# Projecting z directly behind x of its chunk, with silu reading z from its PSUM bank

## The chip, the cores and the metric

The kernel runs as one program on all 8 cores of one Trainium2 chip. Each core computes one of the 8 sequences, and no core waits for another. The metric is the device time in microseconds of the slowest core. Five engines work side by side on a core, each through its own instructions in order: TensorE (PE; its weight loads are listed as PEld), VectorE (DVE), ScalarE (ACT), GpSimd (POOL) and SyncE (SP), which issues nearly all DMA transfers. Engines wait for each other on semaphores.

## The reference

One layer of a Mamba block, then a small routed feed-forward block. Per sequence of 1024 tokens with 128 features:

```
h  = layernorm(x)
xz = h @ in_proj_w.T            # 128 -> 2 x 256
x, z = split(xz)
x  = silu(causal_conv4(x) + conv_b)
dt, B, C = split(x @ x_proj_w.T)
dt = softplus(dt @ dt_proj_w.T + dt_proj_b)
h_t = exp(dt_t*A) * h_(t-1) + dt_t*x_t*B_t     # 256 channels x 16 states
y  = (h_t . C_t) + x * D
out = (y * silu(z)) @ out_proj_w.T + residual
x1  = layernorm(x + out)
# then: mix of three neighbouring tokens, 9 small paths, argmax of scores
# picks one path for each token, residual, two layernorms
```

All of it is float32 but a few selection matrices.

## The kernel before

**Tiling.** The 1024 tokens are cut into five chunks of 156, 248, 248, 248 and 124 tokens (`CH`). For each chunk the 256 channels are two blocks k of 128, and the 16 states of a channel are worked off in groups, so that a chunk is eight units s of the recurrence (`W = 8`, 40 units in all). Per unit: ACT computes the decays exp(dt*A) into one of two PSUM tiles `dec` (`decays`, four activations), DVE or POOL multiplies dt*u by B (`product_with_b`), DVE runs the scan (`scan`), POOL multiplies the states by C into `yc` (`times_c`), and PE adds these up in `by_bank` (`sum_states`). DVE then multiplies y by silu(z) in place (`gate`, twice a chunk), PE projects out (`project_out`), and the feed-forward work of the chunk follows while the next chunk's units run.

**Ahead of a chunk's units** its inputs are made: PE transposes normalised tokens (`transpose_tokens`), ACT copies them to `ht` (`copy_transposed`), PE convolves and projects x (`project_xa`, `project_xb`: eight matmuls), ACT applies silu (`silu_x`), PE projects dt, B and C together (`project_dbl`), ACT copies them to `xd` (`copy_dbl`), PE projects dt (`project_dt`), and ACT, DVE and POOL form softplus(dt) and dt*u (`softplus_parts` on ACT, `softplus_small` on DVE, `softplus_sum` on POOL). SP writes dt, dt*u, B and C to DRAM and reads them back replicated over partitions (`dt_rep`, `du_rep`, `bc_rep`).

**z.** PE projects z of the chunk with two matmuls (`project_z`, L533) into bank 0. ACT copies it from the bank to `zs` (`copy_z`, L836) and, in a later window, applies silu in place in `zs` (`silu_z`, L840), raising `z_ready`, for which `gate` waits. Chunk 0's z goes into bank 1 and is read by silu straight from the bank (L981).

**Windows of silu.** ACT has one table of functions loaded at a time. `silus(q)` (L968) loads the table with silu and tanh, does what is due there (tanh and a copy for the feed-forward part, silu of x, silu of z), and loads the table with exp and ln again. There is one such window ahead of each of the chunks 1 to 4 (its silu of x) and one for the tanh of the feed-forward part of each of the chunks 1 to 3 (chunk 4's is apart, L1028); `z_window` puts silu of z into the first window after its copy.

**Order.** Every engine runs through half steps q, two for each unit, and at each q does the named jobs whose number fits: `before(c, name)` counts back from the first half step of chunk c (table `BEFORE`), `past(c, name)` counts from the first half step after it (tables `PAST` for chunks 0 to 2, `NEAR` for chunk 3, `LAST` for chunk 4). These numbers are written by hand; so are the PSUM banks (`BANK`, `LASTBANK`) and the list of jobs before the loop (`PROLOGUE`). PE takes a bank (`take`) only when the job that held it before has been read out, which it learns from `bank_free`. Banks 0 and 1 serve everything outside the recurrence until the last scan; x and z use bank 0, the transposes bank 1, and dbl and dt bank 1.

## Time and profile before

| | us |
|---|---|
| median of 3 runs | 192.62 |
| lowest, highest | 192.14, 192.87 |
| the profiled execution, device time | 193.9 |
| its span on the slowest core (core 0), first to last instruction | 191.8 |
| spans of the 8 cores | 186.5 to 191.8 |

The profiled execution took 1.28 us longer than the median of the runs, and 2.1 us of its time lie outside the span. A page of the profile gives the engines' busy time, the chain of work that ended last (each step followed back to what released it), and groups of instructions with the idle time ahead of them. The timeline gives, for each instruction or run of alike ones, its start and length, and in brackets how long its engine stood idle before it and who ended that wait. An idle engine costs time only if others wait for it in turn.

### The profile page before, as it was taken

Reading aid. Unit: us, or ns where it says so; the run is one execution under the profiler, and the core shown is the slowest. Engines: PE = TensorE matmul, PEld = TensorE weight load, DVE = VectorE, ACT = ScalarE, POOL = GpSimd, SP = SyncE. Lnnn points to the kernel's source line nnn. Section 1 sums busy time; section 2 is a strip of 40 time slices with the busy share of each in tenths; the row PEclk is TensorE's granted clock in tenths of the full one; section 3 lists DMA queues with packets and bytes.
Section 4 is the critical chain, followed back from the end, with each engine's and each line's share of the span. In section 5 each row is a group of like instructions: output and inputs, shape, how many; then the busy total and the mean of one; then the engine's idle time right before and its main releaser. Section 6 shows DMA issues by size and latency. Waiting matters only on the chain.

```text
span 191.8 us, 2646 instructions; the slowest of 8 cores (186.5 to 191.8 us)
## 1 busy us (share of the span) xinstructions
PE 148.6 (77%) x766; PEld 92.2 (48%) x766; DVE 149.6 (78%) x254; ACT 129.9 (68%) x315; POOL 129.5 (68%) x106
## 2 busy tenths in 40 slices
PE   6866979798455799747898744999978998869740
PEld 2335956475341366343446422765342576529620
DVE  4387798976799999399996779997997499982533
ACT  4345878896967584986679794146988067954942
POOL 0347235995889999979999997959987638410000
PEclk9999995658856557865578675588865585855875
DMA  4605381499857970265980011572000000000100
GB/s 72 194 0 137 90 209 52 114 172 214 194 139 184 185 189 0 75 91 124 215 195 1 3 47 37 94 127 44 0 0 0 3 0 27 2 3 2 41 27 14
DMA packets 10000, 15.91 MB, mean 83 GB/s; under 512 B 2561, under 2 KB 7297, under 8 KB 9986
## 3 DMA queue, kind: packets, MB, share of 16 engines
q1 hardware_dynamic: 9986, 15.75, 36.9%
q8 instruction: 6, 0.10, 0.2%
q14 instruction: 8, 0.07, 0.2%
HBM read 13.15 MB, written 2.59 MB: 82 GB/s over the span
## 4 chain that ended last, share of the span: by engine, by line
PE 29%; ACT 20%; DVE 18%; issue 11%; POOL 11%; DMA 6%; SPq 3%; DVEq 0%; POOLq 0%; ACTq 0%
DVE st L1257 7%; ACT dec L902 6%; PE bank L509 5%; POOL yc L1087 4%; DMA bc_rep<-bc_rows 4%; PE by_bank L603 4%; POOL st L1066 4%; PE bank L621 3%; DMA head<-in_head 2%; ACT L972 2%; DVE sp_t L1180 2%; ACT L985 2%; PE bank L549 2%; PE bank L617 2%; SPq L443 2%
## 5 line engine op out<-in xcount | busy, mean ns | idle before, releaser
L1257 DVE TENSOR_TENSOR_SCAN st<-dec,st 128x996 f32<-128x996 f32 (+2 forms) x40 | 73.9, 1858 | 10.1 <-ACT dec L902 10.0
L1087 POOL TENSOR_TENSOR yc<-st,bc_rep 128x992 f32<-128x992 f32 (+2 forms) x39 | 70.5, 1814 | 15.6 <-DVE st L1257 15.5
L902 ACT ACTIVATE dec<-dt_rep,head 128x248 f32<-128x248 f32 (+2 forms) x156 | 58.7, 421 | 11.1 <-DVE st L1257 11.1
L1066 POOL TENSOR_TENSOR st<-du_rep,bc_rep 128x992 f32<-128x992 f32 (+2 forms) x18 | 35.5, 1974 | 0.6 <-DMA bc_rep<-bc_rows 0.6
L603 PE MATMUL by_bank<-yc,mid 128*32 128x248 f32 (+2 forms) x320 | 30.0, 466 | 1.5 <-POOL yc L1087 1.5
L1240 DVE TENSOR_TENSOR st<-du_rep,by_bank 128x992 f32<-128x992 f32 (+2 forms) x18 | 18.1, 1004 | 2.8 <-DMA du_rep<-du_rows 2.8
L509 PE MATMUL bank<-ht,wcx 128*128 128x248 f32 (+1 forms) x64 | 18.3, 458 | 0.0
L509 PEld LDWEIGHTS bank<-ht,wcx 128*128 128x128 f32 x64 | 14.9, 258 | 3.7 <-issue 1.5
L603 PEld LDWEIGHTS by_bank<-yc,mid 128*32 128x32 f32 x320 | 8.7, 130 | 14.4 <-issue 7.6
L911 ACT ACTIVATE rs<-mv,eps 128x2 f32<-128x2 f32 (+2 forms) x14 | 4.1, 291 | 15.9 <-DVE mv L1278 10.4
L621 PE MATMUL bank<-tail,zs 128*128 128x128 f32 (+1 forms) x36 | 9.4, 403 | 3.5 <-DVE zs L1265 3.5
L648 PE MATMUL bank<-xm,tail 128*128 128x256 f32 (+3 forms) x18 | 7.9, 550 | 3.6 <-ACT u L826 1.9
L617 PE MATMUL bank<-xt,ident 128*128 128x128 f32 (+1 forms) x18 | 4.8, 407 | 6.7 <-DVE hid L1314 2.5
L621 PEld LDWEIGHTS bank<-tail,zs 128*128 128x128 f32 (+1 forms) x36 | 6.4, 244 | 6.2 <-DVE zs L1265 4.0
L985 ACT ACT_TABLE_LOAD x7 | 9.0, 1283 | 0.1
L972 ACT ACT_TABLE_LOAD x7 | 9.0, 1283 | 0.1
L640 PE MATMUL bank<-x1t,diag_mix 128*128 128x256 f32 (+1 forms) x18 | 8.0, 600 | 0.0
L549 PE MATMUL bank<-u,mid 128*96 128x248 f32 (+2 forms) x20 | 6.1, 447 | 2.3 <-ACT u L819 1.4
L587 PE MATMUL by_bank<-xd,mid 32*128 32x248 f32 (+2 forms) x20 | 6.8, 477 | 1.2 <-DVE st L1240 1.2
L1151 POOL TENSOR_TENSOR x1b<-x,tail 128x384 f32<-128x384 f32 (+2 forms) x3 | 2.2, 726 | 8.2 <-DVE x L1285 6.9
L617 PEld LDWEIGHTS bank<-xt,ident 128*128 128x128 f32 (+1 forms) x18 | 3.0, 234 | 9.7 <-DVE hid L1314 4.1
L538 PE MATMUL bank<-ht,head 128*128 128x248 f32 (+2 forms) x20 | 7.5, 523 | 0.0
(182 smaller groups left out, 267.8 us busy)
## 6 DMA issues: line engine op xcount, KB each, us to landing
dt_rep<-dt_rows SPq DMA_DIRECT2D x24, 124.0 KB, 4.3
du_rep<-du_rows SPq DMA_DIRECT2D x24, 124.0 KB, 4.8
bc_rep<-bc_rows SPq DMA_DIRECT2D x12, 186.0 KB, 4.5
tail<-in_tail SPq DMA_DIRECT2D x1, 800.0 KB, 5.1
dt_rows<-dtv SPq DMA_DIRECT2D x6, 124.0 KB, 1.8
du_rows<-duv SPq DMA_DIRECT2D x6, 124.0 KB, 1.8
bc_rep<-bc_rows SPq DMA_DIRECT2D x4, 156.0 KB, 3.4
dt_rep<-dt_rows SPq DMA_DIRECT2D x8, 62.0 KB, 3.3
```

Source lines behind the costliest of these rows:

```text
L509: last = mm(cols, wcx[:, i, k * P:(k + 1) * P], ht[:, START[c] + i:START[c + 1] + i], start=i == 0, stop=i == DC - 1)
L549: last = mm(bank[0:DR + 2 * DS, 0:CH[c]], xpw[:, k, :], u[:, k, tok(c)], start=k == 0, stop=k == BLK - 1)
L603: last = mm(y_bank[DW * j:DW * j + DW, 0:CH[c]], ssum[:, :], products_of(s)[:, j, :], start=False, stop=n == NG - 1)
L617: mm(cols[0:rows, i, :], ident2[:, 0:rows], xt[:, t, :], start=i == 0, stop=False)
L621: last = mm(cols[0:rows, i, :], g[:, k, t * P:t * P + rows], wo[:, k, :], start=False, stop=k == BLK - 1 and i == 0)
L902: last = activate(cols[:, j, 1:], times[:, j, :], ACT.Exp, scale=a_cols[:, J * k + j, n:n + 1])
L972: table("silu_and_others")
L985: table("natural_log_exp_and_others")
L1066: tt(segments(s)[:, :, 1:], replicas(du_rep, c)[:, :, k, :], bc_of(c)[:, 0, n, :].unsqueeze(1).broadcast_to([P, J, CH[c]]), ALU.mult).then ...
L1087: tt(products_of(s), segments(s)[:, :, 1:], bc_of(c)[:, 1, n, :].unsqueeze(1).broadcast_to([P, J, CH[c]]), ALU.mult).then_inc(cmul_done, 1)
L1240: tt(segments(s)[:, :, 1:], replicas(du_rep, c)[:, :, k, :], b_bank[:, i * CH[c]:(i + 1) * CH[c]].unsqueeze(1).broadcast_to([P, J, CH[c]]) ...
L1257: nc.vector.tensor_tensor_scan(states, dec[s % 2][:, 0:size], states, 0.0, ALU.mult, ALU.add).then_inc(scan_done, 1)
```

## The change

Three things are changed. First, `copy_z` is gone, `silu_z` reads the bank where PE left z and frees it, and the semaphore `z_ready` and `gate`'s wait for it are gone. Second, `project_z` moves from 13 to 20 half steps ahead of its chunk, so that it stands one half step behind `project_xb`, and silu of z lands in the window of silu of x of the same chunk. It still uses bank 0, as x does. Third, a number of other places and banks in the tables are different: the transposes move to bank 0 and one half step earlier, `project_b` one earlier, the feed-forward jobs by a step or a few (most of them in the last chunk), and `MIXW`, `FIRST_B` and `NORM0` by one or two. As one line of the file is gone ahead of the engines' code, line numbers in the changed kernel are one lower on PE, 5 lower on most of ACT and 7 or 9 lower on POOL and DVE.

```diff
-BEFORE = dict(TRANSPOSE=-24, PROJ_XA=-21, PROJ_XB=-21, SILU=-19, PROJ_DBL=-19, ...
-              PROJ_Z=-13, PROJ_B=-7, XD=-19, PARTS=-17, Z_ACT=-12, TR_ACT=-24)
+BEFORE = dict(TRANSPOSE=-25, PROJ_XA=-21, PROJ_XB=-21, SILU=-19, PROJ_DBL=-19, ...
+              PROJ_Z=-20, PROJ_B=-8, XD=-19, PARTS=-17, Z_ACT=-21, TR_ACT=-23)
...
-LAST = dict(X1B=9, ... ROOT1=1, NORM1=6, X1T=14, TABLE=14, HB=15, HA=19, ... ROOT3=36, ...
+LAST = dict(X1B=9, ... ROOT1=3, NORM1=4, X1T=6, TABLE=12, HB=12, HA=17, ... ROOT3=43, ...
...
-LASTBANK = dict(out=6, HB=5, HA0=5, scores=2, choice=2, MA0=4, MB=2, Y=3)
-BANK = dict(transpose=1, x=0, dbl=1, dt=1, z=0, ...
+LASTBANK = dict(out=2, HB=2, HA0=2, scores=4, choice=6, MA0=4, MB=2, Y=5)
+BANK = dict(transpose=0, x=0, dbl=1, dt=1, z=0, ...
...
-            def copy_z(c):
-                act.wait_ge(*full("z", c))
-                activate(zs[:, :, tok(c)], halves(bank_of("z", c), CH[c]), ACT.Copy).then_inc(free_sem("z", c), 1)
-
             def silu_z(c):
-                act.wait_ge(*freed("z", c))
-                activate(zs[:, :, tok(c)], zs[:, :, tok(c)], ACT.Silu).then_inc(z_ready, 1)
+                act.wait_ge(*full("z", c))
+                activate(zs[:, :, tok(c)], halves(bank_of("z", c), CH[c]), ACT.Silu).then_inc(free_sem("z", c), 1)
...
-                    if c > 0 and q == before(c, "Z_ACT"):
-                        copy_z(c)
...
                 dve.wait_ge(*freed("z", c))
-                if c > 0:
-                    dve.wait_ge(z_ready, c)
```

**PE at the start.** `L509` is the convolution of chunk 1 in bank 0, `L538` projects z (156 columns: chunk 0; 248 columns: chunk 1), `L549` is `project_dbl`, `L565` is `project_dt`; `bank_free0` rises when silu of x has read bank 0. Before:

```order
L509 MATMUL bank0<-ht,wcx 128x248 [waits bank_free1,wcx_ready,bank_free0]
L509 MATMUL bank0<-ht,wcx 128x248 x7
L538 MATMUL bank1<-ht,head 128x156 [waits wz_loaded,bank_free1]
L538 MATMUL bank1<-ht,head 128x156
L549 MATMUL bank1<-u,mid 96x248 [waits bank_free0,bank_free1]
L549 MATMUL bank1<-u,mid 96x248
```

and now:

```order
L508 MATMUL bank0<-ht,wcx 128x248 [waits bank_free1,wcx_ready,bank_free0]
L508 MATMUL bank0<-ht,wcx 128x248 x7
L537 MATMUL bank1<-ht,head 128x156 [waits wz_loaded,bank_free1]
L537 MATMUL bank1<-ht,head 128x156
L537 MATMUL bank0<-ht,head 128x248 [waits bank_free0]
L537 MATMUL bank0<-ht,head 128x248
L548 MATMUL bank1<-u,mid 96x248 [waits bank_free0,bank_free1]
```

z of chunk 1 now stands between z of chunk 0 and `project_dbl` of chunk 1, and waits for silu of x of chunk 1.

**ACT in the window ahead of chunk 3** (those ahead of chunks 2 and 4 change alike). `L826` is silu of x, `L842` silu of z, `L849` is `copy_dbl`, `L902` are decays. Before, where `zs<-zs` is z of chunk 2:

```order
L972 ACT_TABLE_LOAD
L826 ACTIVATE u<-bank0,head 128x248 [waits bank_full0]
L826 ACTIVATE u<-bank0,head 128x248
L842 ACTIVATE zs<-zs 128x2x248 [waits bank_free0]
L985 ACT_TABLE_LOAD
L849 ACTIVATE xd<-bank1 96x248 [waits b_full,bc_stored,bank_full1]
```

and now, where it is z of chunk 3:

```order
L967 ACT_TABLE_LOAD
L825 ACTIVATE u<-bank0,head 128x248 [waits bank_full0]
L825 ACTIVATE u<-bank0,head 128x248
L837 ACTIVATE zs<-bank0 128x2x248 [waits bank_full0]
L980 ACT_TABLE_LOAD
L844 ACTIVATE xd<-bank1 96x248 [waits b_full,bc_stored,bank_full1]
```

Silu of z now reads bank 0 and waits until PE, which for its part waits for silu of x, has filled that bank again.

**PE ahead of the convolution of chunk 3.** `L603` is `sum_states`, `L504` the transposes of tiles 6 and 7, `L587` is `project_b`. Before:

```order
L603 MATMUL by_bank<-yc,mid 32x248 [waits cmul_done]
L603 MATMUL by_bank<-yc,mid 32x248 x3
L504 MATMUL bank1<-head,hn 128x128 [waits bank_free1,hn_ready]
L504 MATMUL bank1<-head,hn 128x128
L587 MATMUL by_bank<-xd,mid 128x248 [waits dve_prod,bank_free1]
L587 MATMUL by_bank<-xd,mid 128x248
```

and now:

```order
L503 MATMUL bank0<-head,hn 128x128 [waits bank_free0,hn_ready]
L503 MATMUL bank0<-head,hn 128x128
L602 MATMUL by_bank<-yc,mid 32x248 [waits cmul_done]
L602 MATMUL by_bank<-yc,mid 32x248 x3
L586 MATMUL by_bank<-xd,mid 128x248 [waits dve_prod,bank_free1]
L586 MATMUL by_bank<-xd,mid 128x248
```

The transposes stand ahead of the sum for which PE waits, no longer behind it.

## Rows read from the trace of the kernel before

**Rows 1.** spans of the cores and their mean granted TensorE clock

```profile
core 0: 191.8 us, clock 0.708
...
core 4: 186.5 us, clock 0.811
```

**Rows 2.** the page, part 1: busy us (share of the span), instructions

```profile
PE 148.6 (77%) x766; PEld 92.2 (48%) x766; DVE 149.6 (78%) x254; ACT 129.9 (68%) x315; POOL 129.5 (68%) x106
```

**Rows 3.** a stretch: us, then busy PE, PEld, DVE, ACT, POOL, granted clock

```profile
57.00:79.00 22.00, 18.35 (x85) 10.25 (x84) 18.72 (x15) 15.06 (x34) 22.00 (x13) 0.62 0.57 130
```

**Rows 4.** timeline of DVE: start us, us, what, [idle before, who ended it]

```profile
29.69 1.47 DVE L1257 TENSOR_TENSOR_SCAN st<-dec,st 128x628 f32<-128x628 f32 x1 [0.43 <-ACT dec L902]
...
33.41 0.41 DVE L1180 SCALAR_TENSOR_TENSOR sp_t<-sp_t,sp_y 128x248 f32<-128x248 f32 x1
...
49.73 2.23 DVE L1257 TENSOR_TENSOR_SCAN st<-dec,st 128x996 f32<-128x996 f32 x1 [1.14 <-ACT dec L902]
...
79.65 2.23 DVE L1257 TENSOR_TENSOR_SCAN st<-dec,st 128x996 f32<-128x996 f32 x1 [3.37 <-ACT dec L902]
```

**Rows 5.** groups by line and shape: busy us, mean ns, idle before

```profile
L842 ACT ACTIVATE zs<-zs 128x496 f32<-128x496 f32 x3 | 1.8, 609 | 0.0
...
L838 ACT ACTIVATE zs<-bank 128x496 f32<-128x496 f32 x3 | 1.7, 567 | 0.0
```

**Rows 6.** the chain that ended last, 118 to 142 us

```profile
123.82 0.86 PE bank L538 x4
...
124.70 0.38 ACT zs L838
```

**Rows 7.** timeline of ACT, the window ahead of chunk 1

```profile
25.50 0.83 ACT L826 ACTIVATE u<-bank,head 128x248 f32<-128x248 f32 x2 [1.10 <-PE bank L509]
26.22 0.43 ACT L981 ACTIVATE zs<-bank 128x312 f32<-128x312 f32 x1
...
28.27 1.32 ACT L902 ACTIVATE dec<-dt_rep,head 128x156 f32<-128x156 f32 x4
```

**Rows 8.** two stretches, columns as in rows 3

```profile
26.70:27.95 1.25, 1.25 (x4) 0.64 (x4) 1.25 (x2) 1.25 (x1) 0.00 (x0) 0.83 0.71 234
33.20:35.20 2.00, 2.00 (x12) 1.23 (x12) 1.90 (x4) 2.00 (x8) 1.55 (x3) 0.50 0.00 0
```

**Rows 9.** timeline of PE: z of chunk 1

```profile
33.18 2.02 PE L538 MATMUL bank<-ht,head 128*128 128x248 f32 x4
```

**Rows 10.** the chain that ended last, 40 to 56 us

```profile
42.21 7.50 DMA bc_rep<-bc_rows
```

**Rows 11.** timeline of POOL, 41 to 82 us

```profile
52.05 2.51 POOL L1087 TENSOR_TENSOR yc<-st,bc_rep 128x992 f32<-128x992 f32 x1
...
81.96 2.46 POOL L1087 TENSOR_TENSOR yc<-st,bc_rep 128x992 f32<-128x992 f32 x1 [0.48 <-DVE st L1257]
```

**Rows 12.** timeline of ACT, the window ahead of chunk 3

```profile
74.97 0.83 ACT L826 ACTIVATE u<-bank,head 128x248 f32<-128x248 f32 x2 [2.46 <-PE bank L509]
75.69 0.61 ACT L842 ACTIVATE zs<-zs 128x496 f32<-128x496 f32 x1
```

**Rows 13.** timeline of PE ahead of the convolution of chunk 3

```profile
64.14 1.05 PE L603 MATMUL by_bank<-yc,mid 128*32 128x248 f32 x8 [1.36 <-POOL yc L1087]
65.13 0.69 PE L504 MATMUL bank<-head,hn 128*128 128x128 f32 x2
```

**Rows 14.** timeline of PE ahead of chunk 4

```profile
106.67 1.41 PE L648 MATMUL bank<-xm,tail 128*128 128x256 f32 x4 [1.89 <-ACT u L826]
```

**Rows 15.** timeline of DVE, 79 to 142 us

```profile
113.74 3.85 DVE L1180 SCALAR_TENSOR_TENSOR sp_t<-sp_t,sp_y 128x248 f32<-128x248 f32 x1
...
126.32 0.73 DVE L1285 TENSOR_SCALAR x<-bank,mv,rs 128x128 f32<-128x128 f32 x2 [0.37 <-ACT rs L913]
...
132.30 2.23 DVE L1257 TENSOR_TENSOR_SCAN st<-dec,st 128x996 f32<-128x996 f32 x1 [1.04 <-ACT dec L902]
```

**Rows 16.** timeline of ACT near the end

```profile
183.92 0.27 ACT L952 ACTIVATE oh_t<-dec 9x128 bf16<-9x128 f32 x1 [0.39 <-PE dec L686]
```

More of the change, by code:

```diff
@@ L54 @@
 TAIL = dict(wo=BLK * DM, w1=PATHS * PW + PW, w2=3 * DM, gamma=DM, beta=DM, pathsel=3 * P)
-BEFORE = dict(TRANSPOSE=-24, PROJ_XA=-21, PROJ_XB=-21, SILU=-19, PROJ_DBL=-19, PROJ_DT=-18, SOFT=-15, POOL_SOFT=-13,
-              PROJ_Z=-13, PROJ_B=-7, XD=-19, PARTS=-17, Z_ACT=-12, TR_ACT=-24)
-PAST = dict(X1B=7, GATE0=-5, GATE1=2, OUT0=2, OUT=2, STAT1=5, ROOT1=5, NORM1=6, X1T=4, MIX=6, HB=11, HA=13,
-            HA_ACT=14, SCORES=13, CHOOSE=14, CHOICE=15, CHOICE8=16, KEEP=17, DVE_KEEP=18, SECOND0=20, SECOND=20,
-            STAT2=24, ROOT2=25, NORM2=26, ROOT3=37, NORM3=39, OUT3=38, X1T_ACT=6, MIX_ACT=9)
@@ L72 @@
-FIRST_B = 4
-NORM0 = 1
+BEFORE = dict(TRANSPOSE=-25, PROJ_XA=-21, PROJ_XB=-21, SILU=-19, PROJ_DBL=-19, PROJ_DT=-18, SOFT=-15, POOL_SOFT=-13,
+              PROJ_Z=-20, PROJ_B=-8, XD=-19, PARTS=-17, Z_ACT=-21, TR_ACT=-23)
+PAST = dict(X1B=7, GATE0=-5, GATE1=2, OUT0=2, OUT=2, STAT1=5, ROOT1=5, NORM1=6, X1T=4, MIX=6, HB=11, HA=14,
+            HA_ACT=14, SCORES=12, CHOOSE=14, CHOICE=15, CHOICE8=15, KEEP=16, DVE_KEEP=18, SECOND0=20, SECOND=20,
+            STAT2=24, ROOT2=25, NORM2=26, ROOT3=32, NORM3=39, OUT3=37, X1T_ACT=6, MIX_ACT=9)
@@ new lines @@
+NEAR = dict(X1B=10, GATE0=-6, GATE1=2, OUT0=2, OUT=3, STAT1=3, ROOT1=4, NORM1=7, X1T=5, MIX=10, HB=11, HA=12,
+            HA_ACT=12, SCORES=13, CHOOSE=14, CHOICE=14, CHOICE8=14, KEEP=16, DVE_KEEP=17, SECOND0=19, SECOND=21,
+            STAT2=23, ROOT2=26, NORM2=24, ROOT3=32, NORM3=30, OUT3=33, X1T_ACT=6, MIX_ACT=10)
+LAST = dict(X1B=9, GATE0=-7, GATE1=2, OUT0=2, OUT=2, STAT1=3, ROOT1=3, NORM1=4, X1T=6, TABLE=12, HB=12, HA=17,
+            HA_ACT=25, SCORES=14, CHOOSE=13, CHOICE=18, CHOICE8=27, KEEP=20, DVE_KEEP=16, SECOND0=11, SECOND=43,
+            STAT2=19, ROOT2=31, NORM2=29, ROOT3=43, NORM3=34, OUT3=29, X1T_ACT=8)
@@ L75 @@
+FIRST_B = 2
+NORM0 = 2
 LATE = 4
 STEPS = UNITS + 1 + max(*LAST.values(), max(NEAR.values()) - 2 * W) // 2
-LASTBANK = dict(out=6, HB=5, HA0=5, scores=2, choice=2, MA0=4, MB=2, Y=3)
-BANK = dict(transpose=1, x=0, dbl=1, dt=1, z=0, out=1, x1t=1, mix=1, HB=1, HA0=0, HA1=1, scores=1, choice=0, MA0=1,
+LASTBANK = dict(out=2, HB=2, HA0=2, scores=4, choice=6, MA0=4, MB=2, Y=5)
+BANK = dict(transpose=0, x=0, dbl=1, dt=1, z=0, out=1, x1t=1, mix=1, HB=1, HA0=0, HA1=1, scores=1, choice=0, MA0=1,
             MA1=1, MB=0, Y=0)
-MIXW = 46
+MIXW = 47
@@ L294, in build @@
         u_ready = sem("u_ready")
-        z_ready = sem("z_ready")
         sp_exp = sem("sp_exp")
@@ L834, in norm3, with silu_z @@
                 last.then_inc(out_ready, 1)
-            def copy_z(c):
+            def silu_z(c):
                 act.wait_ge(*full("z", c))
-                activate(zs[:, :, tok(c)], halves(bank_of("z", c), CH[c]), ACT.Copy).then_inc(free_sem("z", c), 1)
-            def silu_z(c):
-                act.wait_ge(*freed("z", c))
-                activate(zs[:, :, tok(c)], zs[:, :, tok(c)], ACT.Silu).then_inc(z_ready, 1)
+                activate(zs[:, :, tok(c)], halves(bank_of("z", c), CH[c]), ACT.Silu).then_inc(free_sem("z", c), 1)
             def copy_dbl(c):
```

6 lines of the change are left out of this document (removed).

## The prediction, made before the changed kernel ran

> **What bounds the kernel now.** I read the spans of the cores, the engines' busy time, the chain that ended last, and then each place of the change on the timelines. Core 0 sets the time; a faster core shows a higher granted clock [rows 1]. No engine is full over the span: DVE is busy for 78% of it, PE 77%, ACT and POOL 68% [rows 2]. So the bound moves. From 57 to 79 us POOL is busy without a gap [rows 3], and the timeline has it nearly so up to 117 us. Ahead of that the kernel is a row of hand-overs: softplus of dt, SP's transfers, and ACT's decays, for which DVE's scan waits just behind each window of silu [rows 4]. After 118 us PE and DVE take turns. So an edit's worth depends on whether it lies in a silu window, where ACT is late, or in ACT's open work, where it waits for DVE's scans and has time to spare.
>
> **The change, part by part.** I work out the span of the profiled execution on core 0, 191.8 us.
>
> *Removed.* Four copies of z: three of 0.567 us [rows 5] and one of 0.38 us [rows 6]. What silu costs from the bank is not in the trace for this shape; bounds are the copy from the bank (0.567) and silu in place (0.609) [rows 5], and I take 0.6. The copies of chunks 1 to 3 lie in ACT's open work and are worth nothing; chunk 4's lies on the chain and is costed below. The dropped wait of `gate` costs nothing either way: z is ready long before y.
>
> *Window ahead of chunk 1.* In the trace silu of x ends at 26.33 (25.50 + 0.83, which overlaps a little), silu of chunk 0's z at 26.65, and behind a table load and `copy_dbl` the decays begin at 28.27 [rows 7]. Now PE may fill bank 0 only from 26.33 on. z of 248 columns takes four passes: 2.02 us [rows 9] where the granted clock is 0.50, the lower level; four passes of `project_dbl` with as many columns take 1.25 us where it is 0.83 [rows 8]. That second stretch is this very place, so I take 1.25. z ends at 27.6, silu of z at 28.2 instead of 26.65: ACT comes 1.5 us later. `project_dbl`, queued behind z on PE, ends at 28.85, before ACT's next table load does, and adds nothing. Who waits: DVE waited 0.43 us for these decays already [rows 4]. The same ACT queue holds softplus of chunk 1, from which the delay goes to POOL, to SP, and to the replicated B and C, through whose transfer (7.50 us from 42.21) the chain goes [rows 10] to POOL's product, the first thing it does for the next chunk. **+1.5.**
>
> *Window ahead of chunk 2.* Silu of z, directly behind silu of x before, now waits for z's 1.25 us. DVE's scan at 49.73 waited 1.14 us for decays and ends at 51.96 [rows 4]; POOL's `yc` of that unit begins at 52.05, right behind POOL's own product [rows 11]. There is no slack on core 0. **+1.2** (0 if the transfers on another core leave that much slack, 1.3).
>
> *Window ahead of chunk 3.* Silu of x ends at 75.80 and silu of z at 76.30 [rows 12]. PE has a sum to finish first (to about 76.0), so z ends at 77.3 and its silu at 77.9: +1.5. DVE waited 3.37 us for the decays behind it [rows 4] and POOL 0.48 us for the scan [rows 11], so it counts. Against it: ACT waited 2.46 us for the convolution [rows 12], which runs in a queue of PE without a gap from 64.14. The transposes, 0.6 us of that queue, now stand ahead of the sum before which PE was idle for 1.36 us [rows 13]. **+0.9.**
>
> *Window ahead of chunk 4.* Silu of chunk 3's z leaves the tanh window in front (-0.6). z has half the columns here; at the same clock that is 0.65 to 0.9 us with 0.4 us of silu behind it. The hidden projection, 1.41 us of PE [rows 14], now stands behind z, `project_dbl` and a sum, so its copy on ACT is late and the decays end 0.3 us later than before. But POOL is full up to 117.3 us, and DVE's softplus step of 3.85 us ends just behind it, at 117.6 [rows 15]. **0.**
>
> *Behind the out projection of chunk 2 (120 to 135 us).* z of chunk 4 took 0.86 us of PE on the chain and its copy 0.38 us of ACT behind that [rows 6]. Both go. Next late: DVE's own product, as DVE waited only 0.37 us for the root at 126.32; later the 0.86 us come off PE's queue to the transposes of x1, for which ACT holds back decays, and DVE waited 1.04 us for these [rows 15]. **-0.9** (-0.4 to -1.0).
>
> *The end.* DVE now works out chunk 4's choice ahead of the means for chunk 3's last norm, while it waits for ACT's root. ACT still has to normalise two tiles before it copies the choice; it waited 0.39 us for PE there [rows 16], and only that goes. The other moves in the last chunk leave the order around the long waits as it was. **-0.4** (-1.0 to +0.3).
>
> *Other moves* (`FIRST_B`, `NORM0`, `MIXW`, a step here and there) shift work between places where nobody waits: 0, give or take 0.3.
>
> Sum: 1.5 + 1.2 + 0.9 + 0 - 0.9 - 0.4 = **+2.3 us**, a span of 194.1. The profiled execution of 193.9 us would be one of 196.2; the same difference on the median of 192.62 gives **194.9**.
>
> **The rivals.**
>
> *A softplus step slips free (faster).* DVE's step of 3.85 us at 113.74 [rows 15] ends just behind an instruction of POOL, and the same step on as many columns took 0.41 us at 33.41 [rows 4]. The change moves this step against POOL's instructions. If it finds a gap, DVE is free up to 3.4 us sooner, and it is DVE's next work for which the projection at 118.8 waits: 2.3 - 3.4 = -1.1, or 191.5. It decides if the step begins before POOL's next product does. Against it: POOL has no gap there.
>
> The Trainium skill, GPSIMD Engine Reference, Specifications, says that POOL shares its SBUF interfaces with VectorE and contends with DVE instructions of two SBUF inputs; the row agrees in kind, and by that rule the steps of the other chunks can be lengthened as well as freed.
>
> *The delays grow (slower still).* z at the lower clock costs 2.02 instead of 1.25 us three times [rows 8, 9], or another softplus step falls behind a product of POOL (about 2 us): 197.1. Against it: in the trace the stretch behind silu of x has the upper clock.
>
> *The delays are hidden (no change).* The second and third window lose their 1.25 us of z in waits that end elsewhere (the transfers, the convolution), as the slack differs from core to core, and the slowest core need not be core 0. Left are 1.5 - 0.6 - 0.4, about +0.5: 193.1. Against it: the waits of rows 4 are for ACT.
>
> **How the numbers follow.** The forecast with its bounds (193.6 to 196.3) has 0.60, slower still 0.08, no change 0.18, faster 0.14. About 0.5%, or 0.96 us, is what a measurement of this kernel can tell from no change. Slower by more than that: 0.60 + 0.08, less 0.02 for the forecast's lower edge, is 0.66; within it 0.19; faster 0.15. The range, 191.8 to 196.6, leaves out most of the slower rival and most of the faster one.
>
> **What would show it.** Right: in ACT's timeline an idle time of about 1.2 us before silu of z, ended by PE, in the windows ahead of chunks 1, 2 and 3; decays at about 29.8 instead of 28.27; POOL's first `yc` of chunk 1 at about 54.8 instead of 52.05; the scan at 79.65 about 3.5 us later; no stop of ACT at the place of 124.70. Wrong: z's four passes well under 1 us; POOL's `yc` at 52.05 less than a microsecond later; or the scan at 79.65 in its old place.

## The result and the profile after

| | before | after |
|---|---|---|
| median of the runs, us | 192.62 | 197.56 |
| lowest, highest | 192.14, 192.87 | 197.38, 197.61 |
| the profiled execution, device time | 193.9 | 197.38 |
| its spans, core by core | 186.5 to 191.8 | 193.0 to 195.4 |

The changed kernel is slower: ratio 1.0259, 95% interval 1.0219 to 1.0299, which is 4.94 us. The forecast was +2.3 us, 194.9, and its range ended at 196.6. The direction was right, the size was not. Executions of a program on all 8 cores fall into a faster or a slower state here: ratios and intervals in this text compare only those in the faster one, while medians take in all.

The page after (of core 3, the slowest now), against [rows 2] (of core 0), and three of the cores, against [rows 1]:

```profile
PE 139.0 (71%) x766; PEld 87.1 (45%) x766; DVE 148.9 (76%) x254; ACT 128.9 (66%) x311; POOL 129.0 (66%) x106
```

```profile
core 0: 194.1 us, clock 0.756
...
core 3: 195.4 us, clock 0.779
core 4: 195.1 us, clock 0.703
```

No engine does more work. Core 0, on which the prediction was worked out, went from 191.8 to 194.1: +2.3, the number of the forecast. But before it was one of two slow cores (the other six had 186.5 to 189.3); now all eight lie within 2.4 us. The other six lost more, and that is what the forecast lacks.

**Where it is lost.** To see that, I take the start of one named instruction in both traces, as the median over the 8 cores of the profiled execution. "Saved states 12" is POOL's copy of the states behind unit 12, and so on.

| | before | after | later by |
|---|---|---|---|
| saved states 4 (behind the first window) | 36.47 | 38.09 | 1.6 |
| saved states 12 (behind the second) | 64.00 | 67.22 | 3.2 |
| saved states 20 (behind the third) | 93.95 | 97.67 | 3.7 |
| saved states 24 (the fourth) | 110.56 | 114.25 | 3.7 |
| saved states 32 (behind the out projection of chunk 2) | 144.00 | 146.75 | 2.75 |
| DVE's scan of unit 32 | 144.79 | 148.43 | 3.6 |
| PE begins the second part of the out projection of chunk 3 | 148.44 | 153.22 | 4.8 |
| DVE's first statistics of its result | 150.45 | 156.24 | 5.8 |
| the end of DVE's last instruction | 186.89 | 192.00 | 5.1 |

So 2.75 us come from the windows and what is regained behind them, and 3 more within 10 us around the out projection of chunk 3. These medians carry scatter: four of the experiments below (e8, e10, e12, e13) run the same program as the kernel before up to silu of x of chunk 2, and it ends at 44.5, 46.0, 45.7 and 45.1 in them and at 45.8 in the kernel before. Half a microsecond in such a median says nothing; distances between two instructions of one execution say more.

**The windows.** I show core 3, the slowest now and next to the fastest before, so that it shows more than the median loss: 8.4 us, of which 2.2 are there before its first window (its silu of x begins at 24.67 before and 26.92 now; over the 8 cores the median of this start hardly moved, 25.59 and 25.66). ACT (silu of z is L837, silu of x L825); the first two lines are the first window, the next two the second, then the third and fourth:

```profile
28.94 0.58 ACT L837 ACTIVATE zs<-bank 128x496 f32<-128x496 f32 x1 [0.87 <-PE bank L537]
...
31.11 1.32 ACT L897 ACTIVATE dec<-dt_rep,head 128x156 f32<-128x156 f32 x4
...
48.73 0.82 ACT L825 ACTIVATE u<-bank,head 128x248 f32<-128x248 f32 x2 [3.54 <-PE bank L508]
50.74 0.58 ACT L837 ACTIVATE zs<-bank 128x496 f32<-128x496 f32 x1 [1.20 <-PE bank L537]
...
79.69 0.58 ACT L837 ACTIVATE zs<-bank 128x496 f32<-128x496 f32 x1 [1.19 <-PE bank L537]
...
111.89 0.38 ACT L837 ACTIVATE zs<-bank 128x248 f32<-128x248 f32 x1 [0.80 <-PE bank L537]
```

The stop in front of each silu of z is there: 1.2 us in the second and third window, 0.87 in the first, where silu of chunk 0's z fills the rest, and 0.8 in the fourth (up to 1.3 on other cores). Silu from the bank takes 0.58 (I had taken 0.6). Behind the second window DVE and POOL wait in turn, where [rows 4] and [rows 11] had 1.14 us and nothing:

```profile
54.77 2.23 DVE L1250 TENSOR_TENSOR_SCAN st<-dec,st 128x996 f32<-128x996 f32 x1 [3.10 <-ACT dec L897]
```

```profile
57.08 2.46 POOL L1080 TENSOR_TENSOR yc<-st,bc_rep 128x992 f32<-128x992 f32 x1 [2.63 <-DVE st L1250]
```

In front of silu of x of chunk 2 ACT waited 1.02 us on this core before (1.0 to 2.3 over the cores) and waits 3.54 now (2.1 to 3.7): the convolution of chunk 2 comes late.

```profile
42.95 0.83 ACT L826 ACTIVATE u<-bank,head 128x248 f32<-128x248 f32 x2 [1.02 <-PE bank L509]
```

PE on core 3, before and after:

```profile
36.23 1.07 PE L587 MATMUL by_bank<-xd,mid 32*128 32x248 f32 x4 [3.20 <-DVE st L1240]
37.23 0.47 PE L603 MATMUL by_bank<-yc,mid 128*32 128x156 f32 x8
37.63 5.27 PE L509 MATMUL bank<-ht,wcx 128*128 128x248 f32 x16
```

```profile
39.93 1.99 PE L586 MATMUL by_bank<-xd,mid 32*128 32x248 f32 x4 [3.85 <-DVE st L1233]
41.84 0.75 PE L602 MATMUL by_bank<-yc,mid 128*32 128x156 f32 x8
42.52 6.17 PE L508 MATMUL bank<-ht,wcx 128*128 128x248 f32 x16
```

The same work takes 6.8 us before and 8.9 after: PE waits in both (3.20 and 3.85 us), but in the second it comes out of the wait at 1.2 GHz (four matmuls in 1.99 us, 1.07 before). The change made this the rule: before, four of the eight cores came out of this wait at the upper clock; now six come out at the lower one, and on the other two the clock falls within 0.4 us. The Trainium skill (TensorE: Matmul & The Clock Gate, HAM oscillation) tells of this pattern, a wait of PE after which the next piece of work starts at the lower clock. The trace agrees where the clock fell within the wait, as on core 3 now (at 37.5, in a wait from 36.1 to 39.9); on core 3 before, it fell at 37.6, 1.4 us after the wait had ended.

**The out projection of chunk 3.** ACT (`hid` is the copy of the hidden projection), before and after, then DVE (first line before) and PE after, all on core 3:

```profile
141.52 0.58 ACT L945 ACTIVATE hid<-bank,head 128x384 f32<-128x384 f32 x1 [1.28 <-PE bank L648]
```

```profile
147.73 0.58 ACT L940 ACTIVATE hid<-bank,head 128x384 f32<-128x384 f32 x1 [1.85 <-PE bank L647]
149.01 0.58 ACT L940 ACTIVATE hid<-bank,head 128x384 f32<-128x384 f32 x1 [0.70 <-PE bank L647]
```

```profile
142.77 1.20 DVE L1257 TENSOR_TENSOR_SCAN st<-dec,st 128x500 f32<-128x500 f32 x1 [0.28 <-ACT dec L902]
...
150.27 1.20 DVE L1250 TENSOR_TENSOR_SCAN st<-dec,st 128x500 f32<-128x500 f32 x1 [1.33 <-ACT dec L897]
...
157.40 0.68 DVE L1265 BATCH_NORM_STATS2 bn<-bank 128x6 f32<-128x128 f32 x3 [2.62 <-PE bank L620]
```

```profile
145.06 1.05 PE L602 MATMUL by_bank<-yc,mid 128*32 128x248 f32 x8 [0.90 <-POOL yc L1080]
146.05 2.93 PE L647 MATMUL bank<-xm,tail 128*128 128x384 f32 x4
...
153.05 1.32 PE L616 MATMUL bank<-xt,ident 128*128 128x128 f32 x6
154.17 3.20 PE L620 MATMUL bank<-tail,zs 128*4 128x128 f32 x12
```

and PE before, on core 3 and then on core 0:

```profile
145.57 1.02 PE L617 MATMUL bank<-xt,ident 128*128 128x128 f32 x6
146.43 1.98 PE L621 MATMUL bank<-tail,zs 128*4 128x128 f32 x12
```

```profile
149.40 1.74 PE L617 MATMUL bank<-xt,ident 128*128 128x128 f32 x6
150.94 2.73 PE L621 MATMUL bank<-tail,zs 128*4 128x128 f32 x12
```

Two things. The hidden projection of chunk 2 (L647) stands behind a sum that waits for POOL, since `HA`, its half step in the table `PAST`, went from 13 to 14, one of the small moves that the shortened diff leaves out: ACT waits 1.85 and 0.70 us for its halves, where it had waited 0 and 1.28, and the decays behind it hold up the scan for 1.33 (0.28 before). And the out projection, for which DVE waits, takes 4.3 us instead of 2.8. Core 0 had that length already before, and core 1 too; after, all eight cores have it (4.05 to 4.99). The granted clock (third number from the end) says why; two stretches of core 3 after, then one before:

```profile
150.00:153.00 3.00, 1.56 (x14) 0.43 (x11) 2.30 (x4) 2.93 (x12) 3.00 (x4) 0.98 0.00 0
153.00:157.40 4.40, 4.40 (x24) 2.88 (x20) 1.78 (x3) 1.55 (x6) 2.35 (x3) 0.61 0.02 4
```

```profile
145.50:148.40 2.90, 2.90 (x24) 2.10 (x20) 1.80 (x3) 0.53 (x2) 2.90 (x3) 1.00 0.03 6
```

Now the clock rises at 150 and falls again at 153.5, behind pauses of PE of 0.57 and 0.86 us. Before, on this core, it fell at 136.6, rose at 143.4 and stayed up until 153.7.

### The profile page after: what moved, and what is told of

The parts are those of the page before. It is cut to its first block, busy times and chain, and to the rows that moved or that the text cites. A ratio compares the mean times of both kernels' runs of the same rounds, so it can differ in the third digit from the quotient of the medians.

```text
span 195.4 us, 2642 instructions; the slowest of 8 cores (193.0 to 195.4 us)
## 1 busy us (share of the span) xinstructions
PE 139.0 (71%) x766; PEld 87.1 (45%) x766; DVE 148.9 (76%) x254; ACT 128.9 (66%) x311; POOL 129.0 (66%) x106
## 4 chain that ended last, share of the span: by engine, by line
PE 35%; DVE 23%; ACT 19%; issue 10%; POOL 9%; DMA 2%; DVEq 0%; SPq 0%; POOLq 0%; ACTq 0%
DVE st L1250 10%; PE bank L508 7%; ACT dec L897 7%; POOL yc L1080 5%; PE by_bank L602 4%; PE bank L620 3%; POOL st L1059 3%; PE bank L647 3%; DVE sp_t L1173 2%; PE bank L537 2%; PE by_bank L586 2%; DVE st L1233 2%; ACT L967 2%; DMA convr<-in_convw 2%; ACT L980 2%
## 5 line engine op out<-in xcount | busy, mean ns | idle before, releaser
L602 PE MATMUL by_bank<-yc,mid 128*32 128x248 f32 (+2 forms) x320 | 26.6, 415 | 4.7 <-POOL yc L1080 3.6
L508 PE MATMUL bank<-ht,wcx 128*128 128x248 f32 (+1 forms) x64 | 16.8, 427 | 0.0
L508 PEld LDWEIGHTS bank<-ht,wcx 128*128 128x128 f32 x64 | 13.8, 240 | 3.5 <-issue 1.6
L602 PEld LDWEIGHTS by_bank<-yc,mid 128*32 128x32 f32 x320 | 7.5, 119 | 15.1 <-POOL yc L1080 6.9
L620 PE MATMUL bank<-tail,zs 128*128 128x128 f32 (+1 forms) x36 | 9.9, 418 | 4.6 <-DVE zs L1256 4.6
L616 PE MATMUL bank<-xt,ident 128*128 128x128 f32 (+1 forms) x18 | 4.2, 364 | 6.9 <-DVE hid L1305 2.8
L647 PE MATMUL bank<-xm,tail 128*128 128x256 f32 (+3 forms) x18 | 8.4, 589 | 0.6 <-ACT xm L921 0.6
L629 PE MATMUL bank<-head,x 128*128 128x128 f32 x8 | 2.4, 370 | 8.6 <-DVE x L1276 7.3
L1173 DVE SCALAR_TENSOR_TENSOR sp_t<-sp_t,sp_y 128x248 f32<-128x248 f32 (+1 forms) x5 | 8.5, 1696 | 0.0
L599 PE MATMUL by_bank<-u,diag_d 128*128 128x248 f32 (+2 forms) x20 | 6.8, 428 | 0.6 <-DVE zs L1256 0.6
L586 PEld LDWEIGHTS by_bank<-xd,mid 32*128 32x128 f32 x20 | 4.1, 238 | 6.8 <-issue 5.6
```

The lines of the kernel that those rows point to most:

```text
L508: last = mm(cols, wcx[:, i, k * P:(k + 1) * P], ht[:, START[c] + i:START[c + 1] + i], start=i == 0, stop=i == DC - 1)
L586: last = mm(b_bank[:, i * CH[c]:(i + 1) * CH[c]], bsel[DR:DR + 2 * DS, i, :], xd[DR:DR + 2 * DS, c % 2, 0:CH[c]], start=True, stop=True)
L602: last = mm(y_bank[DW * j:DW * j + DW, 0:CH[c]], ssum[:, :], products_of(s)[:, j, :], start=False, stop=n == NG - 1)
L620: last = mm(cols[0:rows, i, :], g[:, k, t * P:t * P + rows], wo[:, k, :], start=False, stop=k == BLK - 1 and i == 0)
L647: return mm(dst, w1[:, cols], mixed_of(c), start=True, stop=True)
```

## The experiments

Each of e1 to e16 was compared with the kernel before on the same chip and at the same time; its medians there were 191.8 to 192.1. The first line is compared with the 192.62 above.

| run | median, us | ratio, 95% interval |
|---|---|---|
| the change | 197.56 | 1.0219 to 1.0299 |
| e1, z alone | 198.51 | 1.0291 to 1.0361 |
| e2, the rest alone | 195.93 | 1.0177 to 1.0260 |
| e3, the change with `HA=13` | 195.47 | 1.0137 to 1.0211 |
| e4, the change with the last chunk's tables as before | 196.90 | 1.0229 to 1.0296 |
| e5, e3 with z in bank 1 | 195.41 | 1.0147 to 1.0220 |
| e6, e3 with half a convolution twice | 198.86 | 1.0304 to 1.0402 |
| e7, e3 with half the convolution early | 198.59 | 1.0311 to 1.0388 |
| e8, z in bank 1, chunk 1 kept | 194.95 | 1.0125 to 1.0199 |
| e9, e8 with the other tables | 195.05 | 1.0080 to 1.0194 |
| e10, e8 with fillers in the hidden projection | 193.67 | 1.0059 to 1.0132 |
| e11, z of chunk 1 alone | 195.05 | 1.0083 to 1.0201 |
| e12, e8 with z of chunk 4 kept too | 195.41 | 1.0116 to 1.0215 |
| e13, e10 with fillers in the masks | 194.10 | 1.0094 to 1.0150 |
| e14, e13 with fillers in the transposes | 193.87 | 1.0061 to 1.0126 |
| e15, e3 with fillers in the transposes | 194.22 | none: two comparable executions |
| e16, the kernel before with these fillers | 191.54 | 0.9978 to 1.0021 |

### The change taken apart: e1 to e4

e1 is the kernel before with

```diff
-              PROJ_Z=-13, ... Z_ACT=-12
+              PROJ_Z=-20, ... Z_ACT=-21
```

and `copy_z` and `z_ready` gone; e2 has every other number of the change.

> The kernel before with the z part of the change alone: z projected 20 half steps ahead of its chunk, silu reads the bank, no copy; every other number and bank in the tables as before. Theory (two sources: the three windows cost about 3.6 us up to chunk 4 and 0.9 come back behind the out projection of chunk 2, the other 2.4 us of the measured +4.9 come from the moved steps at the end): about +2.7, or +3.3 since the transposes stay behind the sum, 195.3 to 195.9. Rival (the loss at the end follows from the later z too, as everything there then starts at another moment against POOL and the clock): 197 to 198. Second rival (the windows are hidden, the tables cost all): 192.6 to 193.5.

> The changed kernel's tables with z as before (projected 13 half steps ahead, copied by ACT, silu in place in the next window). Theory (two sources): the windows cost nothing here, the moved steps at the end about +2.4, less 0.6 for the earlier transposes: 194.4 to 195.0. Rival (the end's loss follows from z): 192.0 to 193.0.

Measured: +6.3 (by the ratio) and +3.9. The parts don't add up, so neither theory of two sources stands as worded: e1 is 0.3 beyond its first rival (197 to 198), and e2 is above both of its cases. e1 has the saved states 12 later by 3.0, those of unit 32 by 3.9, and the first statistics of chunk 3 by 6.3: its out projection runs at 1.2 GHz on seven of eight cores, with `HA` at 13. So the z part alone can put it there too. e2 has a loss of its own that the change hasn't: its transposes wait in bank 0 for ACT's copy of z (5.16 us of PE), a copy that the change removes. It says little of the change.

```diff
-PAST = dict(... HA=14, ...
+PAST = dict(... HA=13, ...
```

> The changed kernel with the hidden projection of the feed-forward part of chunks 0 to 2 back one half step earlier (13 half steps past the chunk, not 14), so that it no longer stands behind a sum on PE. In the changed kernel's trace ACT waits 1.85 and 0.70 us for it and DVE's scan of unit 32 waits 1.33 us for decays. Theory: about -0.9 against the changed kernel, 196.7. If the lower granted clock of the out projection of chunk 3 follows from these stops too: -2 to -3, 194.5 to 195.6. Rival (the stop is hidden, the loss lies in the last chunk's tables): 197.3 to 197.6.

Measured: 195.47, the expected case with the clock. The line of PE on core 3 is that of before again:

```profile
151.79 1.02 PE L616 MATMUL bank<-xt,ident 128*128 128x128 f32 x6
152.65 1.98 PE L620 MATMUL bank<-tail,zs 128*4 128x128 f32 x12
```

and so is the clock over it, where the change had 0.61:

```profile
153.00:156.00 3.00, 3.00 (x28) 2.35 (x28) 1.82 (x8) 0.94 (x3) 2.00 (x2) 1.00 0.00 0
```

From the saved states 32 to the first statistics it takes 6.45 us in the kernel before, 9.49 in the change and 6.68 in e3: 2.8 of the 3.0 us are gone, on seven of eight cores (core 7 still has the projection at 1.2 GHz). The last instruction comes 2.2 us earlier than in the change. That is what one half step of one job on PE cost.

```diff
-LAST, LASTBANK of the changed kernel
+LAST, LASTBANK of the kernel before
```

> The changed kernel with the two tables of the last chunk (steps and banks of its out projection and feed-forward part) as before. Theory: the choice of chunk 4, which the change made 1.7 us earlier, is lost again, and what stands between it and the end gives 1.4 us back: 197.3 to 198.0. Rival (the last chunk's tables hold the loss at the end): 195.0 to 196.0, about -2 against the changed kernel.

Measured: 196.90, a ratio of 1.0263 against 1.0259 for the change, the same. The time is below the expected 197.3 because the kernel before was 0.6 faster beside it as well. The last chunk's tables hold no loss, and no gain either.

### The stops for z: e5, e8, e11

```diff
+   bank of z: 1 if c > 1 else 0
```

> The kernel of e3 with z of chunks 2 to 4 projected into bank 1, not bank 0: PE then need not wait until silu of x has read bank 0, and silu of z stands behind silu of x without a stop; z of chunk 1 stays in bank 0. Theory of the prediction (the wait of ACT for z's four passes sets each window, 1.2 us in the second, 0.9 to 1.5 in the third, part of them in the fourth): about -2 against e3, 193.0 to 193.9. Rival (the delay comes from the convolution, which now runs at the lower clock and comes late, and the stop for z is covered by waits behind it): within 0.5 of e3, 195.0 to 196.0.

Measured: as e3. But the edit took away little of the stop, as a sum stands between silu of x and z in PE's queue; ACT on core 3:

```profile
48.37 0.58 ACT L837 ACTIVATE zs<-bank 128x496 f32<-128x496 f32 x1 [0.87 <-PE bank L537]
```

instead of 1.19. The saved states 12 came 0.5 earlier, which is no more than the scatter. The run can't tell what the stop is worth.

```diff
+   z of chunks 2 to 4: PROJ_Z=-20, Z_ACT=-21, bank 1, no copy
    z of chunk 1: PROJ_Z=-13, Z_ACT=-12, bank 0, copied
```

> The kernel before, all its other numbers and banks kept, with z of chunks 2 to 4 projected 20 half steps ahead into bank 1 (free there), read by silu without a copy in the window of silu of x; z of chunk 1 keeps its place and its copy. The same edit as the change with neither of its two waits (z for silu of x, the first window). Theory (the stops for z are what the z part costs, 6.5 us measured in e1): 191.5 to 192.5, as the kernel before, less 0.9 behind the out projection of chunk 2 if that gain is real. Rival (z's work on PE ahead of dbl, and its absence further on, where it kept the clock up, cost the same without the stops): 195 to 198.

Measured: +3.0, but little of it in the windows. The saved states 12, 20 and 32 come at 63.66, 94.42 and 143.78 against 64.00, 93.95 and 144.00. There is no stop in the first window and 0.37 us in the second, and nothing is lost there. In the third the stop is still 1.18 us long, as a sum of PE stands in front of z; from the saved states 12 to 20 it costs 0.8, which is regained behind the out projection of chunk 2. So this kernel isn't free of stops. What is left of the loss lies around the out projection of chunk 3 (4.9 us from DVE's last product to its statistics, 3.1 before).

```diff
-   z of chunk 1: 9 half steps ahead of its chunk, copied
+   z of chunk 1: 16 half steps ahead, silu reads the bank
```

> The kernel before with z of chunk 1 alone moved behind silu of x and read from the bank; z of the other chunks is projected, copied and activated as before. The prediction's term for the first window: +1.5. Theory now: +1.2 in the window, and 1 to 1.5 more in the convolution of chunk 2, which PE then reaches later and at 1.2 GHz for longer, since it has nothing to do in the place that z of chunk 1 had: +2.2 to +2.8 by the saved states of unit 12 (measured on the traces), and 194.5 to 195.5 in time. Rival (the first window costs its 1.2 to 1.5 and no more, the later windows cost the rest): 193.2 to 193.6.

Measured: 195.05, inside the theory's range, but by luck. Silu of x of chunk 2 ends 1.2 later and the saved states 12 come 0.9 later. This execution began its first window 0.5 earlier; counted from the end of silu of x of chunk 1, it is 1.45 for the decays of the first window, 1.75 for silu of x of chunk 2 and 1.4 for the saved states 12, not 2.2 to 2.8. So the first window costs its 1.5 us, and the convolution of chunk 2 adds about 0.3 (5.78 us long, 5.29 before), which is within the scatter; a part of 1 to 1.5 us for it isn't borne out. By the saved states 32 the loss is gone (-0.3). Then the out projection runs at 1.2 GHz again on seven of eight cores, +1.6 at the end, and this is what brings the time into the range.

Put side by side, the second window is a plain sum: silu of x of chunk 2 ends later by 1.7 (e1), 2.1 (e3), 1.2 (e11) and earlier by 1.3 (e8); add the stop for z and the silus there less the one of 0.61 that stood there before (+1.2, +1.2, -0.6, +0.9), and one has +2.9, +3.3, +0.6 and -0.4; measured at the saved states 12 are +3.0, +3.4, +0.9 and -0.3. The first term of each is that execution's own and holds its scatter (e8 has no edit ahead of that place), but the rest of the sum doesn't: from the end of silu of x of chunk 2 to the saved states 12 it is +1.2, +1.3, -0.3 and +1.0 against the kernel before. So the stop in the second window costs what it lasts.

### The convolution of chunk 2: e6, e7, e15, e16

```diff
+   project_xa(2) right behind transpose_tokens(2); TR_ACT two earlier for chunk 2
-   project_xa(2) in its old place                  # e7 only, e6 does both
```

> The kernel of e3 with the first half of the convolution of chunk 2 worked out twice: once more right behind the transposes, where PE stands idle (for which ACT copies them two half steps earlier), and again in its place. It adds work alone and changes no result. Theory A (in the changed kernel PE stands idle for longer ahead of this convolution, since z of chunk 1 is gone from there, and so it runs at 1.2 GHz for longer; 5.9 to 6.2 us against 5.3): the convolution gets the upper clock back, 0.5 to 1.5 faster than e3, 194.0 to 195.0. Theory B (the clock there doesn't follow from this idle time, or the convolution is late for its place in the queue alone): 195.3 to 196.0, not faster than e3.

> The kernel of e3 with the first half of the convolution of chunk 2 moved right behind the transposes, so that PE does it in the idle time ahead of the B projection of chunk 1. In the changed kernel ACT waits 3 us for this convolution in the window ahead of chunk 2. Theory (the window ahead of chunk 2 is set by the end of the convolution, which is behind PE's queue): silu of x of chunk 2 ends 2 to 2.5 us earlier than in e3, of which the transfers leave 1 to 2.4: 193.1 to 194.5. Rival (the transfers of chunk 1's rows, or POOL, set the scans there anyway): 195.0 to 195.5.

Measured: both 3 us slower than e3. Neither filled the pause: the convolution can't start before ACT has copied the transposed tokens, and ACT does that late. PE on core 4 of e7:

```profile
38.92 3.65 PE L508 MATMUL bank<-ht,wcx 128*128 128x248 f32 x8 [4.65 <-ACT ht L815]
...
45.80 3.68 PE L508 MATMUL bank<-ht,wcx 128*128 128x248 f32 x8
```

These 8 passes at 1.2 GHz take as long as 16 at 2.4 (below). On core 2 the clock rose at 41, the second half took 1.94 us, and silu of x came 4.5 us sooner than on core 4; the slowest core sets the time. Two cores of eight are late like this in e7, and two in e6. e6 has the out projection of chunk 3 at 2.4 GHz on all eight cores and is slow all the same; e7 has it at 1.2.

```diff
+   for _ in range(8):      # c == 2
+       for i, t in enumerate(range(a, b)):
+           nc.tensor.transpose(bank[:, i * P:(i + 1) * P], hn[:, t, :], ident[:, :])
```

The transposes need nothing that is late, so that they do fill the pause.

> The kernel of e3 (the changed kernel with its hidden projection half a step earlier) with the transposes ahead of chunk 2 worked out eight more times, in the 3.6 us in which PE waits for DVE there. Theory (the convolution of chunk 2 late and at 1.2 GHz is what the changed kernel loses by the saved states of unit 12): the convolution takes 3.65 to 4.5 instead of 6.05, ACT waits 1.5 to 2.4 us less, 193.1 to 194.2. Rival (the place in the queue sets it, not the clock): 195.2 to 195.8.

Measured: 194.22, at the edge of what was expected; two of its four executions are comparable with the others (194.17 and 194.26). PE on core 3, and its granted clock:

```profile
39.51 3.62 PE L511 MATMUL bank<-ht,wcx 128*128 128x248 f32 x16
```

```profile
39.00:43.00 4.00, 4.00 (x26) 3.32 (x26) 3.28 (x4) 3.73 (x10) 4.00 (x3) 1.00 0.83 179
```

Four cores have 3.62 us, three 4.7 to 4.9, one 6.24; e3 had 4.7 to 6.3, with a median of 6.07. The saved states 12 come 2.4 us earlier than in e3. 2 to 3.3 us of useless work (2.81 on core 3) make the kernel some 1.2 us faster; the rest is lost again at the out projection of chunk 3, which is back at 1.2 GHz on five of eight cores.

e16 adds seven pairs to the kernel before.

> The kernel before with the transposes ahead of chunk 2 worked out seven more times. There the convolution takes 5.27 us and ACT waits 1.0 us for it. Theory: it takes 3.65 to 4.3, of which ACT's wait leaves at most 1.0: 191.0 to 192.0. Rival (the moments at which the clock falls further on move too, and the out projection of chunk 3 loses its upper clock as in e8, e11 and e12): 193.5 to 194.5.

Measured: the same as before, 191.54. That is the expected time, but not by the expected way: the convolution took 3.62 us on two cores (1 and 6) and 5.15 to 5.30 on the other six, as before. The seven pairs took 1.72 us, not 2.9, and left a pause of 1.67. The saved states 12 come 1.2 earlier (a difference within the scatter), those of unit 32 1.8, the last instruction 0.9, and the slowest core 0.3: between them lies what the out projection gives back on some cores.

### The clock ahead of the out projection: e9, e10, e12, e13, e14

e9 is e8 with `PAST` (`HA=13`), `NEAR`, `LAST`, `LASTBANK`, `FIRST_B`, `NORM0` and `MIXW` of the change; e12 is e8 with

```diff
-   z of chunk 4: PROJ_Z=-20, bank 1, no copy
+   z of chunk 4: PROJ_Z=-13, bank 0, copied
```

> The kernel of e8 with the changed kernel's other numbers (feed-forward steps, banks of the last chunk, FIRST_B, NORM0, MIXW) and the hidden projection as in e3; the transposes of a chunk stay where the kernel before has them. No stop for z anywhere. Theory (three parts: the first window and the convolution of chunk 2 cost 2.5 to 3, the out projection of chunk 3 at 1.2 GHz costs 2, the stops for z in the later windows next to nothing): the convolution as in e8, the out projection at the upper clock as in e3, 191.5 to 192.5. Rival (the clock at the out projection falls by its own phase, so that what e8 lost there is lost here too): 194 to 195.

> The kernel of e8 with z of chunk 4 projected, copied and activated in its old place too, behind the out projection of chunk 2; z of chunks 2 and 3 stays in bank 1 without a copy. Theory (without z's matmuls there PE's busy stretch has another phase, and the clock falls 5 us later, under the out projection of chunk 3): the clock falls as in the kernel before, 191.5 to 192.5. Rival (the phase comes from further ahead): 194.5 to 195.5, as e8.

Measured: 195.05 and 195.41, the rival in both. Neither the tables of the change nor z of chunk 4 in its old place brings the upper clock back. (e9 has the stop of 1.18 us in the third window too, so "no stop for z anywhere" didn't hold.)

In the kernel before, on core 3, the clock is low from 137 to 143, under the hidden projection, and high under the out projection:

```profile
137.00:143.00 6.00, 5.68 (x28) 2.71 (x27) 5.58 (x10) 4.54 (x13) 4.40 (x4) 0.50 0.00 0
```

In e8 it is high until 142 and low from there to 152.4. PE on core 3 of e8, and its clock:

```profile
143.11 1.65 PE L650 MATMUL bank<-xm,tail 128*128 128x384 f32 x2 [1.63 <-DVE hot L1311]
...
149.79 1.74 PE L619 MATMUL bank<-xt,ident 128*128 128x128 f32 x6
151.32 2.44 PE L623 MATMUL bank<-tail,zs 128*4 128x128 f32 x12
```

```profile
141.00:142.00 1.00, 0.48 (x2) 0.00 (x0) 1.00 (x3) 1.00 (x4) 1.00 (x2) 1.00 0.00 0
142.00:143.00 1.00, 0.00 (x0) 0.00 (x0) 0.86 (x7) 1.00 (x5) 1.00 (x2) 0.56 0.00 0
147.00:148.00 1.00, 0.35 (x2) 0.05 (x1) 0.80 (x2) 1.00 (x4) 1.00 (x2) 0.50 0.00 0
```

```diff
                     take(name, c)
+                    if c == 2 and name == "HA0":
+                        for _ in range(2):
+                            hidden_block(...)     # the same matmul as below
```

> The kernel of e8 with the first half of the hidden projection of chunk 2 (one matmul of 384 columns, 0.91 us at the upper clock) worked out two more times in front of itself, in the 1.6 us in which PE stands idle before the granted clock falls; it adds 1.8 us of PE work and changes no result. Theory (that idle time lowers the clock under the out projection of chunk 3, where PE is on the chain, 3.0 against 4.2 us): the out projection runs at 2.4 GHz, 1 to 2 faster than e8, 193.0 to 194.0. Rival (the clock falls there anyway): 195 to 196.5, the added work costs what it delays.

Measured: 193.67, in the expected range; 1.8 us of useless work make e8 1.3 us faster. With the pause of 1.63 us filled the clock didn't fall at 142, and the second half of the hidden projection took 0.91 instead of 1.65 us. But it fell at 149, and the out projection was not the part that gained:

```profile
142.97 0.91 PE L650 MATMUL bank<-xm,tail 128*128 128x384 f32 x2 [0.34 <-DVE hot L1314]
...
148.32 1.23 PE L619 MATMUL bank<-xt,ident 128*128 128x128 f32 x6
149.34 3.32 PE L623 MATMUL bank<-tail,zs 128*4 128x128 f32 x12
```

```profile
148.00:149.00 1.00, 1.00 (x13) 0.57 (x6) 1.00 (x4) 0.29 (x2) 1.00 (x2) 0.99 0.06 16
149.00:150.00 1.00, 1.00 (x6) 0.40 (x5) 1.00 (x1) 0.00 (x0) 1.00 (x2) 0.50 0.00 0
```

```diff
+   for _ in range(5):      # c == 2, ahead of MA1: the matmul of MB
+       mm(bank[0:PW, 0:width(c)], pathsel[PW:PW + PATHS, 2, 0:PW], chosen, ...)
```

> The kernel of e10 with one more filler: the small matmul of the masks of chunk 2 (32 rows by 384 columns, 0.22 us) is worked out five more times between the two large ones, in the 1.2 us in which PE waits for DVE's product ahead of the out projection of chunk 3. In e10 the granted clock fell to 1.2 GHz at 149, right under that projection (3.3 us at the lower clock). It adds 1.1 us of PE work. Theory (the pauses of 0.7 and 1.2 us from 145 to 147.2 lower the clock): the out projection in 2 us, 1 to 1.4 faster than e10, 192.3 to 192.7. Rival (the clock falls at that place whatever PE does there): 193.5 to 194.

e14 adds seven pairs of transposes, as above.

> The kernel of e13 with the transposes ahead of chunk 2 worked out seven more times (0.41 us a pair), in the 3.2 us in which PE waits ahead of the B projection of chunk 1, while ACT copies the transposed tokens only at the end of this time. Theory (that pause puts the convolution of chunk 2 at 1.2 GHz, 5.07 us instead of 3.65): silu of x of chunk 2 ends 1 to 1.4 earlier, where DVE's scan waited 2.65 for ACT: 190.9 to 191.7, faster than the kernel before. Rival (the transfers or POOL set that place, or the clock falls later instead): 192.3 to 193.

Measured: 194.10 and 193.87. e13 is its rival, give or take 0.1; e14 lies 0.9 above its rival. In e13 the pauses of 0.68 and 1.22 us were 0.69 and 0.64, and the clock fell at 147.0, again under the out projection, 2.2 us after the last of these pauses:

```profile
146.00:147.00 1.00, 1.00 (x11) 0.43 (x11) 0.92 (x2) 0.45 (x2) 1.00 (x2) 0.98 0.06 16
147.00:148.00 1.00, 1.00 (x6) 0.69 (x6) 1.00 (x3) 0.00 (x0) 1.00 (x2) 0.50 0.00 0
```

In e14 the convolution still took 5.30 us on core 3 (3.62 on one core only), as seven pairs of transposes took 1.7 us there and left a pause of 1.67. No version beats the kernel before.

## Why the prediction was wrong, step by step

- **Window ahead of chunk 1, +1.5:** right. The saved states 4 come 1.6 later; counted from the end of silu of x, the decays begin 1.6 later (e11, this window alone: 1.45). z took 1.10 us on the cores whose upper clock reads 1.00, and up to 1.31 on cores 4 and 5, where it reads 0.81, as it did on core 0 before (the 1.25 taken).
- **Window ahead of chunk 2, +1.2:** the stop came as forecast (1.20 us) and costs what it lasts. The sum of both windows is 2.7, measured 3.2. Most of the missing 0.5 is the convolution of chunk 2, which PE reaches 1.9 us later (41.4 for 39.5) and works off in 5.9 us instead of 5.3; it had no term. As a difference of medians it is no larger than their scatter.
- **Window ahead of chunk 3, +0.9; ahead of chunk 4, 0:** measured +0.5 and 0. The third stop is there (1.19 us). What hides part of it was named, the transposes ahead of the sum: in e1, where they stand in their old place, this window costs 0.9.
- **Behind the out projection of chunk 2, -0.9:** right, from 3.7 to 2.75.
- **The end, -0.4:** not borne out, though within its range of -1.0 to +0.3. From the start of the last tanh to the end of DVE's last instruction it takes 10.56 us before and 10.54 now (median), 9.94 and 10.54 on core 0; three cores have 9.5 to 9.7. e4, with the old tables there, has the same ratio as the change. ACT still waits 0.4 us before the copy of the choice on seven cores.
- **Other moves, 0 give or take 0.3: this is the step that failed.** "shift work between places where nobody waits" isn't so for `HA`. It puts the hidden projection of chunk 2 behind a sum of PE, ACT waits 1.3 to 2.0 us ahead of its first half, and DVE's scan comes 0.9 later. Worse, PE then works off the out projection of chunk 3 at 1.2 GHz on the cores that had 2.4 there. Taking back this one half step (e3) returned 2.8 of the 3.0 us at that place, 2.2 at the end. The sum of the windows and of the regained part, 2.7, was met at 144 us (2.75); within the next ten 3 us were added that no term held.
- **No term for the clock.** This is the wider form of the same step. e1 and e8, with `HA` in its old place, lose 2 us or so at the same projection, so even a forecast that had caught `HA` could not have taken the upper clock there for granted.
- **The base, too:** "the same difference on the median of 192.62". I worked on core 0, the slowest. Its mean clock was 0.708 [rows 1] and its out projection of chunk 3 already ran at 1.2 GHz (4.3 us, 2.8 on core 3), so it had nothing to lose there. In the other executions of the kernel before, taken beside the experiments, no core has a mean clock below 0.768. The time that they lose is that of a core at the usual clock.
- **That core 0 met +2.3 is luck.** By the forecast's steps its saved states 4, 12, 20 and 32 should come 1.5, 2.7, 3.6 and 2.7 later. They came 0.1, 2.4, 2.9 and 1.3 later, since its first window began 0.9 earlier in this execution, and `HA` added 1.2 before its scan of unit 32 (+2.5), for which the sum had nothing.
- **The rivals:** "The delays grow" gave 197.1, near the result, but by z at the lower clock or a longer softplus step; z took 1.10 to 1.31 us in every window, never the 2.02 of the lower clock, and the long softplus step shrank from 3.85 to 3.20 on core 0. It was not that mechanism. The rival with the softplus step did not come about. The Trainium skill's rule on POOL and DVE sharing an interface (GPSIMD Engine Reference, Specifications) changed nothing here: the step is long in both traces.

What stays open is what PE must do for the clock to stay up under the out projection. Filling the pauses moved the moment of the fall (142 to 149 in e10, 147 in e13) and didn't remove it. The kernels that have that projection at 2.4 GHz on most cores (the kernel before, e3, e5, e6 and e16) have it because the clock fell well before it, in e5 at 141 on core 3, and had risen again. Of the five with the change's tables and `HA` at 13 (e3, e5, e6, e7, e15), three have it on at least seven cores, e15 on three, e7 on none. So the half step cost the time in the change, but `HA` at 13 is no rule that keeps the clock up in other versions. That the added 1.6 to 2 us in e8, e9, e11 and e12 are this clock is read from the rows of each; e11 suggests that an edit 100 us ahead moves the fall, but not how.
